# A graph-LSTM and attention kernel: fewer warm-up matmuls, and no memset ahead of the row maximum

### What is the reference?

```python
# x: (32, 256, 128), adj: (256, 256)
h = relu(layernorm(x))
h = relu(einsum('ts,bsh->bth', adj, h @ Wg0 + bg0))      # GCN, two stages
h = relu(einsum('ts,bsh->bth', adj, h @ Wg1 + bg1))
for p in (1, 2, 3, 4):                                    # LSTM over windows of p rows
    last = lstm_last(Wih[p-1], Whh[p-1], ..., windows(h, p))
    h = h.at[:, arange(T // p) * p + p - 1].set(last)
x = x + h
h = relu(layernorm(x))
q, k, v = split_heads(h @ W)                              # 4 heads of 32
attn = softmax(q @ k.T / sqrt(32) + where(adj == 0, -inf, 0))
x = x + attn @ v
```

### Which lines change?

The first group of warm-ups goes from twelve to ten, the second from three to one, the third from four to two. The memset ahead of each unit's maximum (16 in all) and its tile are removed; the waits that stood ahead of it now stand ahead of the first of the two passes.

```diff
-WARM_UP, WARM_UP_STATS, WARM_UP_LATE = 12, 3, 4
+WARM_UP, WARM_UP_STATS, WARM_UP_LATE = 10, 1, 2
@@
-        wait_carrier = sb("wait_carrier", [P, STREAMS * UNITS])
@@ VectorE, stage MX
                     use = ("S", s, stage[2])
                     b, head = unit(stage[2])
-                    n = s * UNITS + stage[2]
                     dve.wait_ge(mask_ready, 1)
                     dve.wait_ge(*was_filled(use))
-
-                    nc.vector.memset(wait_carrier[:, n:n + 1], 0.0)
                     for qt in range(HALF_T):
                         last = nc.vector.tensor_tensor_reduce(
```

### What does the profiler show before the change?

How to read it: one execution, slowest core, us unless ns; L and a number is a source line. 1 busy time by engine, 2 the same in 40 slices (tenths; PEclk the granted TensorE clock), 3 DMA queues, 4 the chain that set the end, 5 groups by cost and what they waited for, 6 DMA issues and landing times.

```text
span 90.5 us, 2063 instructions; the slowest of 8 cores (89.4 to 90.5 us)
## 1 busy us (share of the span) xinstructions
PE 82.5 (91%) x625; PEld 69.2 (76%) x625; DVE 69.0 (76%) x279; ACT 64.0 (71%) x203; POOL 13.0 (14%) x25
## 2 busy tenths in 40 slices
PE   4999999999999899999999999969975998999950
PEld 1355898897999799999999999959554885865620
DVE  1098566368979976747989976897799999999980
ACT  4125440496999979696859967668299999999910
POOL 3045769300000000000050020050200000000000
PEclk9999999999999999999999999999999999999996
DMA  0989899500000000000000000000000000000032
GB/s 17 265 206 119 140 382 343 200 17 4 7 0 4 0 0 0 7 0 0 0 0 0 7 0 0 4 0 4 0 0 7 0 0 0 4 7 0 0 130 101
DMA packets 2890, 4.47 MB, mean 49 GB/s; under 512 B 448, under 2 KB 1856, under 8 KB 2880
## 3 DMA queue, kind: packets, MB, share of 16 engines
q1 hardware_dynamic: 2736, 4.08, 16.2%
q10 hardware_dynamic: 144, 0.26, 0.8%
HBM read 3.82 MB, written 0.52 MB: 48 GB/s over the span
## 4 chain that ended last, share of the span: by engine, by line
PE 77%; ACT 15%; DVE 4%; issue 2%; ACTq 0%; DVEq 0%
PE gate_ps L568 16%; PE gate_ps L603 12%; ACT probs L753 9%; PE gate_ps L565 7%; PE gate_ps L479 6%; ACT gate L723 4%; PE work_ps L535 4%; PE gate_ps L659 3%; PE work_ps L516 3%; PE work_ps L679 2%; PE gate_ps L679 2%; PE work_ps L659 2%; PE gate_ps L582 2%; PE gate_ps L627 2%; PE gate_ps L522 1%
## 5 line engine op out<-in xcount | busy, mean ns | idle before, releaser
L723 ACT ACTIVATE gate<-gate_ps,gate_bias 128x128 f32<-128x128 f32 (+2 forms) x78 | 26.4, 411 | 4.3 <-PE gate_ps L603 2.7
L753 ACT ACTIVATE probs<-probs,neg_max 128x256 f32<-128x256 f32 x32 | 15.8, 502 | 1.7 <-DVE neg_max L944 1.7
L568 PE MATMUL gate_ps<-h_t,wih 128*128 128x128 f32 (+1 forms) x104 | 16.8, 296 | 0.0
L568 PEld LDWEIGHTS gate_ps<-h_t,wih 128*128 128x128 f32 x104 | 14.4, 189 | 0.6 <-issue 0.2
L603 PE MATMUL gate_ps<-h_step,whh 128*128 128x128 f32 (+1 forms) x80 | 12.6, 291 | 0.0
L603 PEld LDWEIGHTS gate_ps<-h_step,whh 128*128 128x128 f32 x80 | 10.9, 190 | 0.2
L730 ACT ACTIVATE tanh_c<-cell 128x256 f32<-128x256 f32 (+2 forms) x22 | 7.9, 360 | 4.2 <-DVE cell L863 2.6
L464 POOL TENSOR_TENSOR rstd<-veps,minus_half 128x1 f32<-128x1 f32 (+1 forms) x6 | 3.5, 599 | 44.4 <-DVE veps L916 44.4
L479 PE MATMUL gate_ps<-warm 128*128 128x512 bf16 x12 | 5.3, 632 | 1.2 <-DVE warm L770 1.2
L753 ACT ACTIVATION_READ_ACCUMULATOR probs<-probs,neg_max 128x1 f32 x32 | 6.3, 196 | 0.0
L944 DVE CUSTOM_DVE_ANT_0 probs<-gate_ps,mask 128x256 f32<-128x256 f32 x16 | 6.0, 419 | 0.0
(11 more groups left out here) (146 smaller groups left out, 194.1 us busy)
## 6 DMA issues: line engine op xcount, KB each, us to landing
xn<-x_nat SPq DMA_DIRECT2D x4, 128.0 KB, 4.5
wih<-wih_t SPq DMA_DIRECT2D x2, 256.0 KB, 5.8
wih<-wih_t SPq DMA_DIRECT2D x1, 512.0 KB, 9.0
whh<-whh_t SPq DMA_DIRECT2D x1, 512.0 KB, 11.1
xt<-x_t SPq DMA_DIRECT2D x1, 512.0 KB, 11.8
out<-y_t SPq DMA_DIRECT2D x4, 128.0 KB, 2.0
adjt<-adj_t ACTq DMA_DIRECT2D x1, 256.0 KB, 3.8
whh<-whh_t SPq DMA_DIRECT2D x1, 256.0 KB, 7.7
```

What stands on the lines that cost most here:

```text
L568: last = mm(gate_ps[s][:, part, at:at + n], wih[:, p - 1, g, :], window(s, i), start=first, stop=FIRST[i], skip_group_check=True)
L723: nc.scalar.activation(gate[:, s, i % 2, g, 0:n], gate_ps[s][:, part, at:at + n], ACT.Tanh, bias=gate_bias[:, p - 1, g:g + 1], scale=(1.0 ...
L753: last = nc.scalar.activation(probs[:, s, stage[2], qt, :], probs[:, s, stage[2], qt, :], ACT.Exp, scale=-1.0, bias=neg_max[:, s, b, qt, h ...
```

### How long did it take before?

| | before |
|---|---|
| median of 3 runs | 92.01 us (91.93 to 92.21) |
| the profiled execution's own time | 92.26 us |
| its span, slowest core | 90.5 us |
| spans of the 8 cores | 89.4 to 90.5 us |
| mean granted TensorE clock, by core | 0.992 to 1.000 |
| TensorE busy | 82.5 us (91%) x625 |
| VectorE busy | 69.0 us (76%) |
| ScalarE busy | 64.0 us (71%) |
| chain that ended last, by engine | PE 77%; ACT 15%; DVE 4%; issue 2% |
| warm-up matmuls L479, out<-in 128x512 bf16 | 12, 5.3 us busy |
| first passes of the maximum, L944 | 32 of about 0.42 us |

### Did it help?

The kernel now needs 0.83% less time.

| | before | after |
|---|---|---|
| median of 20 runs | 92.22 us (91.93 to 92.61) | 91.64 us (lowest 90.75) |
| ratio, 95% interval | | 0.9917 (0.9897 to 0.9936) |
| the profiled execution's own time | 92.26 us | 91.38 us |
| its span, slowest core | 90.5 us (core 1) | 89.6 us (core 4) |
| spans of the 8 cores | 89.4 to 90.5 us | 88.7 to 89.6 us |

The change makes the kernel 0.8% faster, about 0.77 us. The starts in the last two rows of the table are read from the timelines and chains of all 8 cores of the two profiles. A median of all runs holds disturbed ones of the kernel after (up to 99.29 us); the ratio leaves them out.

The account below looks back on a forecast made before the run. TensorE was taken to bound the start: 1.7 us of warm-ups removed, less 0.45 us given back, makes 1.25 us on one core. About 1.1 us on the slowest core gives 90.9 us, range 90.4 to 91.8 us.

Parts of the forecast that it names:

- The memset costs nothing: Attention maximum on VectorE: removing the one-column memset frees at most 0.06 us, counted as 0.0 to 0.1 us.
- The faster matmul rate comes at the same time as before: TensorE's bias product: begun 0.86 us earlier, nearly all of it runs slow, giving back about 0.45 us.
- The next work hardly catches up with its producers: Second G1 on TensorE: would start at 9.3 us with its operand ready at 8.80 us, so hardly any wait.
- Its 1.1 us for the slowest core: Cores with late adjacency keep only the 0.86 us behind the bias product, so the slowest core gains about 1.1 us.
- What lies between follows: Behind G1: TensorE carries 77% of the chain and the rest follows it, so most of the saving reaches the end.
- The way to the other side: Before the bias product, late adjacency: TensorE idles, faster rate some 3 us later, costs 1.5 us, 92.4 us; chance 0.06.

### Why was the prediction right, and what it missed?

The forecast was a kernel 1.2% faster (90.9 us, range 90.4 to 91.8). The measured ratio is 0.9917 (0.9897 to 0.9936), 0.8% faster: the direction and the cause hold, the size is two thirds of what was forecast.

**Main cause, shown.** The removed warm-up matmuls are the gain. With them removed and the memset kept the kernel ran at 0.996 (0.9934 to 0.9985) and, on another chip, at 0.9915 (0.9879 to 0.9951) of the time before; with the memset removed and the warm-ups kept at 0.9996 (0.9984 to 1.0009). Most of it comes from the four warm-ups behind the bias product, each 0.22 us of TensorE time on the path to G1, the first matmuls on the normalised rows: with only these four removed the ratio was 0.9924 (0.9894 to 0.9954).

**The memset costs nothing: right.** It was read from the starts of the passes of the maximum, 0.35 us apart with the memset between them and without. Sixteen memsets of 0.059 us look like 0.94 us of VectorE time, more than the whole gain, and are worth nothing that can be seen. On the slowest core before, the record of fourteen lies inside that of a pass; the other two stood behind a wait, and the pass began 0.04 or 0.05 us after them.

**The faster matmul rate comes at the same time as before, and the bias product pays for the two warm-ups ahead of it: right in kind, too large on that core.** 0.45 us were forecast to be given back; the core that was slowest before gave back 0.20 us (the bias product took 1.43 against 1.23 us), since the faster rate was there by 7.05 us. On another core it gave back 0.34 us (1.59 against 1.25 us). The Trainium skill, TensorE: Matmul & The Clock Gate, Part 1, says that the moment of the change shifts from run to run with the phase of the chip's activity monitor, which is not tied to the kernel's start. The traces agree that the moment is not fixed: twelve warm-ups took from 4.27 us (core 0) to 5.30 us (cores 1 and 6) before the change.

**"The next work hardly catches up with its producers": the step that failed.** The forecast took the readiness of the operands from one core, the slowest before, whose x had landed early (statistics at 4.13 us). On that core all went as forecast and better: G1 started 1.5 us earlier, against 1.25 forecast, and the span fell by 1.3 us. But x lands at a different time on each core. In the changed kernel four of eight cores start G1 exactly 2.60 or 2.61 us after their first statistics, the length of the layer norm, and the new slowest core had its x only at 5.05 us. In every one of the seven profiles with fewer warm-ups the slowest core's chain begins with the landing of x, and in both profiles with all of them it begins with the warm-ups. With three warm-ups fewer again (0.65 us) nothing more was gained: 0.9958 (0.9927 to 0.9988) against 0.996 on the same chip, with TensorE idle for 1.24 us ahead of G1 on its slowest core. The forecast did allow for a late input, but named the adjacency, which costs less: the rows of x have the layer norm between them and TensorE. Its 1.1 us for the slowest core is also no sum: its own reasoning gives 0.86 us for a core with late input and 1.25 us for the others, and the 0.77 us measured lie below both.

**"What lies between follows": missed.** In the profiled executions the latest G1 came 1.38 us earlier (9.08 to 7.70 us, both on core 6, which did not wait for x), more than forecast; 0.82 us were left when the first LSTM steps had been done (30.39 to 29.57 us). On the slowest core the first cell update of VectorE took 1.06 us instead of 0.43, because it began (17.61 us) while GpSimd was computing the low part of a weight by subtraction (17.11 to 18.39 us), which it starts when the weights land, whatever TensorE does. The update ended 0.28 us behind the subtraction; with two of GpSimd's three subtractions replaced by short memsets it took 0.42 or 0.43 us on all 8 cores. Both read SBUF, the update two operands. The Trainium skill, SBUF — State Buffer, "Who interferes with whom", says that a VectorE instruction with two SBUF inputs contends with a GpSimd instruction that reads SBUF, that the shared ports are an exclusive lock, and that the order of issue decides who blocks. The traces agree in both orders: on another core the update began first (16.98 us, 0.42 us long), and GpSimd's subtraction, begun at 17.03 us, took 1.53 us instead of 1.28; that is 0.25 us longer, less than the 0.37 us that the update still ran.

What the block costs one core can be read: with only ten warm-ups left, two cores of one execution began this update at the same 18.43 us. The one under a subtraction took 1.33 us for it, the other 0.43; they reached the same LSTM matmuls at 30.65 and 29.92 us, 0.73 us apart, and their spans were 90.7 and 90.0 us. What it costs the kernel is open: it does so only where it hits the core that decides. With two of the three subtractions gone the ratio was 0.9922 (0.9891 to 0.9952), with them 0.996 (0.9934 to 0.9985), and the intervals overlap. It is not new either: before the change it hit two cores (0.81 and 0.82 us), and by luck of the landings not the slowest.

**The way to the other side did not come.** Thinner warm-ups were to leave TensorE idle ahead of the bias product and delay the faster rate by some 3 us; no run shows such a delay. TensorE was idle there on some cores, for 0.33 us and in one experiment 1.29 us, but the first G1 of no core ran at half rate: its four passes took 0.86 us where TensorE came without a pause, as before, and 1.13 us behind a wait; at half rate they would take 1.7 us, an estimate from twice the 0.86 us.

### What carries over to other kernels?

Warm-up matmuls on a path where TensorE already has work are time on that path: here four of them at the faster rate cost 0.8% and bought nothing. Take them off until TensorE waits for its input; beyond that point nothing more was gained here. Read the readiness of the input on every core, not on the slowest one of the kernel before: a filler hides the spread of the DMA landings, and once it is gone the late landings set the time. An engine that moves forward still meets transfers and conversions that keep their own time, so look on every core at what it will then run beside.

### What did the runs show of the hardware?

- TensorE's rate doubled on every core of the kernel before and after somewhere within the first 7.3 us, 512 columns from 0.43 us (1.2 GHz) to 0.22 us (2.4 GHz). On the slowest core before, the granted clock of the profile read 1.00 from 1 to 5 us, where all its matmuls ran at the slower rate. Here the spacing of the matmuls tells the rate, the granted clock does not.
- A VectorE update that begins under a GpSimd subtraction of 1.28 us ends 0.27 or 0.28 us behind it: 0.78, 0.92 and 1.06 us on three cores of the changed kernel instead of 0.42 or 0.43.
- The changed kernel scatters more. Before, a core whose first statistics came as late as 5.48 us lost nothing at G1. In a repeated run of the whole change two cores had spans of 90.1 and 90.3 us where the six others had 88.6 to 88.9: one had its first statistics at 5.56 us and a blocked cell update (1.24 us), the other its second batch's statistics only at 6.77 us.
